# Attention and quantised FFN: products with v for two key tiles in one block, fp32 units moved to the other slots

**Profile.** How to read it: one execution, slowest core, us unless ns; L and a number is a source line. 1 busy time by engine, 2 the same in 40 slices (tenths; PEclk the granted TensorE clock), 3 DMA queues, 4 the chain that set the end, 5 groups by cost and what they waited for, 6 DMA issues and landing times.

```text
span 1180.2 us, 19518 instructions
## 1 busy us (share of the span) xinstructions
PE 1063.8 (90%) x5578; PEld 448.8 (38%) x5578; DVE 835.7 (71%) x1143; ACT 763.9 (65%) x1474; POOL 632.7 (54%) x681
## 2 busy tenths in 40 slices
PE   3488999999999999999999999999999999999732
PEld 2243434444444444344344444344344444423121
DVE  2457677877768778687868778687878787788332
ACT  1217787767667777667767777667777777777600
POOL 2836262647556575557556575557576576521233
PEclk9998999999999999999999999999999999999965
DMA  3203133332414343242414333232424342320120
GB/s 109 93 32 108 28 90 86 90 109 59 107 47 126 73 118 81 75 109 56 111 49 126 73 113 86 68 104 63 113 57 123 74 126 57 105 78 20 56 64 18
DMA packets 95364, 96.78 MB, mean 82 GB/s; under 512 B 15554, under 2 KB 90946, under 8 KB 95298
## 3 DMA queue, kind: packets, MB, share of 16 engines
q1 hardware_dynamic: 93346, 94.47, 28.9%
q10 hardware_dynamic: 1952, 1.58, 0.5%
HBM read 27.27 MB, written 8.91 MB: 31 GB/s over the span
## 4 chain that ended last, share of the span: by engine, by line
PE 76%; DVE 9%; issue 7%; ACT 4%; POOL 2%; DMA 2%; POOLq 0%; DVEq 0%; ACTq 0%; SPq 0%
PE y_acc L902 19%; PE scoresT L869 17%; PE scores L884 15%; PE shared L855 13%; PE shared L846 10%; DVE rowmax L702 3%; ACT probs L572 3%; DVE f_amax L767 2%; PE shared L829 1%; DVE f L684 1%; PE shared L839 1%; DVE y_recip L755 1%; DMA xn<-in_L_attn_x_dram 1%; PE shared L833 1%; DMA yT<-recips 1%
## 5 line engine op out<-in xcount | busy, mean ns | idle before, releaser
L702 DVE TENSOR_REDUCE rowmax<-scores 128x2 f32<-128x1024 f32 x512 | 620.2, 1220 | 161.8 <-PE scores L884 159.1
L572 ACT ACTIVATE probs<-scoresT 128x512 f32<-128x512 f32 x1024 | 597.4, 601 | 182.8 <-PE scoresT L869 160.1
L869 PE MATMUL scoresT<-q_stack,k_stack 98*128 98x512 bf16 x1024 | 389.5, 385 | 27.2 <-ACT probs L572 23.9
L884 PE MATMUL scores<-k_stack,q_stack 96*128 96x512 bf16 x1024 | 309.1, 383 | 2.9 <-DVE rowmax L702 2.7
L902 PE MATMUL y_acc<-probs,v_ones 128*17 128x512 f32 x2048 | 271.9, 603 | 1.7 <-ACT y_quad L601 1.7
L869 PEld LDWEIGHTS scoresT<-q_stack,k_stack 98*128 98x128 bf16 x1024 | 98.0, 97 | 250.1 <-ACT probs L572 183.9
L884 PEld LDWEIGHTS scores<-k_stack,q_stack 96*128 96x128 bf16 x1024 | 100.8, 99 | 99.3 <-DVE rowmax L702 7.7
L548 ACT ACTIVATE qk<-shared,bqk 128x256 f32<-128x256 f32 x128 | 61.1, 477 | 76.7 <-PE shared L846 76.7
L505 POOL TENSOR_TENSOR parts<-qk,sin_sb 128x512 f32<-128x512 f32 x32 | 41.0, 1281 | 119.0 <-ACT qk L548 119.0
L502 POOL TENSOR_TENSOR parts<-qk,cos_sb 128x512 f32<-128x512 f32 x32 | 46.6, 1458 | 94.8 <-ACT qk L548 94.8
L464 POOL TENSOR_TENSOR parts<-qk,parts 128x1024 bf16<-128x1024 f32 x32 | 68.3, 2137 | 53.5 <-ACT parts L586 53.5
(11 more groups left out here) (80 smaller groups left out, 898.4 us busy)
## 6 DMA issues: line engine op xcount, KB each, us to landing
q_stack<-parts SPq DMA_DIRECT2D x192, 128.0 KB
k_stack<-parts SPq DMA_DIRECT2D x192, 128.0 KB
xn<-in_L_attn_x_dram SPq DMA_DIRECT2D x17, 512.0 KB, 7.7
y_raw<-y_quad SPq DMA_DIRECT2D x128, 64.0 KB
yT<-recips SPq DMA_DIRECT2D x32, 256.0 KB
x<-in_L_attn_x_dram SPq DMA_DIRECT2D x15, 512.0 KB, 3.8
out_dram<-f SPq DMA_DIRECT2D x15, 512.0 KB, 4.7
q_stack<-maxparts SPq DMA_DIRECT2D x128, 4.0 KB, 1.7
```

Source lines behind the costliest of these rows:

```text
L572: nc.scalar.activation(probs[:, h % 8, kt, :], scoresT[kt % 2][:, :], ACT.Exp, scale=SCALE).then_inc(exp_done, 1)
L702: nc.vector.tensor_reduce(rowmax[:, g % 2, col:col + 2], scores[pair][:, :, :], AX.X, ALU.max).then_inc(rowmax_done, 1)
L869: nc.tensor.matmul(scoresT[kt % 2][:, :], k_stack[:, parity(b), h, kt * P:(kt + 1) * P], q_stack[:, parity(b), h, :], start=True, stop=Tru ...
L884: last = nc.tensor.matmul(scores[pair][:, u, :], q_stack[0:ROWS, parity(b), h, qt * P:(qt + 1) * P], k_stack[0:ROWS, parity(b), h, :], sta ...
```

**Timings so far.**

| | before |
|---|---|
| median of three runs | 1180.92 us |
| the profiled execution's own time | 1181.99 us |
| its span | 1180.2 us |
| PE (TensorE matmul) busy | 1063.8 us, 90% |
| DVE (VectorE) busy | 835.7 us, 71% |
| ACT (ScalarE) busy | 763.9 us, 65% |
| POOL (GpSimd) busy | 632.7 us, 54% |
| chain that ended last: PE's share | 76% |
| of it products with v / transposed scores / row scores | 19% / 17% / 15% |
| mean granted TensorE clock | 0.971 of full |

**Computes.**

```python
def reference(x, wq_w, wq_b, wk_w, wk_b, wv_w, wv_b, wo_w, wo_b, rhs):
    h = _layernorm(x)
    q, k, v = (_split_heads(h @ w + b) for w, b in ((wq_w, wq_b), (wk_w, wk_b), (wv_w, wv_b)))  # 16 heads of 16
    q, k = _rope(q, k)
    attn = softmax(einsum('bhqd,bhkd->bhqk', q, k) * 16 ** -0.5)
    x = x + (einsum('bhqk,bhkd->bhqd', attn, v) -> (B, T, D)) @ wo_w + wo_b
    # FFN: both operands are quantised to int8, rows by their largest magnitude
    f = _layernorm(x)
    acc = int8(f / f_scale) @ int8(rhs / rhs_scale)
    return x + acc * f_scale * rhs_scale
```

**Change tried.** The products with v of key tiles 0 and 1 are made in one block in slot kt = 1 of a quad, and those of tiles 2 and 3 in slot kt = 3; slots kt = 0 and 2 have none. The 16 fp32 units of a batch (q, k, v, wo) go two by two, at A and E, to those slots with none. Transposes and FFN stay in the slots with products. The order inside a slot changes on TensorE and ScalarE, position C goes, the two copies of `xqT` become one, and some stages move by a slot.

```diff
--- before.py
+++ after.py
@@ -51,7 +51,7 @@
 
 
 LOAD_X, LN1_STATS, LN1_APPLY = -37, -34, -27
-ROPE_Q, ROPE_K = -20, -17
+ROPE_Q, ROPE_K = -21, -17
 TAKE_PART = ((-17, -14), (-13, -12))
 REST = ((-15, -13), (-12, -12))
 STACK = ((-14, -13), (-12, -11), (-10, -10))
@@ -60,22 +60,22 @@
 SCALE_Y = 27
 PUT_MAX = -2
 LOAD_RES, ADD_BO = 28, 30
-LN2_REUSE, LN2_FIRST, LN2_SECOND, LN2_APPLY = 31, 34, 35, 36
+LN2_REUSE, LN2_FIRST, LN2_SECOND, LN2_APPLY = 31, 33, 35, 36
 QUANT_MAX, QUANT_ROUND = 39, 40
-FINAL_ADD, STORE = 43, 44
-BIAS_SLOT = -23
+FINAL_ADD, STORE = 44, 45
+BIAS_SLOT = -24
 RHS_SLOT = -12
 
-A, C, E = range(3)
+A, E = range(2)
 UNITS = (
-    [("xT", 0, -24, A), ("xT", 1, -24, E)]
-    + [("q", n, -21 + n // 2, (A, E)[n % 2]) for n in range(4)]
-    + [("k", n, -19 + n, E) for n in range(4)]
-    + [("v", n, -12 + n, E) for n in range(3)] + [("v", 3, -9, A)]
+    [("xT", 0, -25, A), ("xT", 1, -25, E)]
+    + [("q", n, -24 + n // 2 * 2, (A, E)[n % 2]) for n in range(4)]
+    + [("k", n, -20 + n // 2 * 2, (A, E)[n % 2]) for n in range(4)]
+    + [("v", n, -12 + n // 2 * 2, (A, E)[n % 2]) for n in range(4)]
     + [("maxT", g, 4 * g - 3, A) for g in range(QUADS)]
-    + [("wo", n, *at) for n, at in enumerate(((33, E), (34, E), (35, A), (35, E)))]
-    + [("xqT", 0, 41, C)]
-    + [("ffn", 0, 42, A), ("ffn", 1, 42, E)]
+    + [("wo", n, 32 + n // 2 * 2, (A, E)[n % 2]) for n in range(4)]
+    + [("xqT", 0, 41, E)]
+    + [("ffn", 0, 43, A), ("ffn", 1, 43, E)]
 )
 FIRST, END = LOAD_X, 16 * (B - 1) + STORE + 1
 LOOP_FROM, LOOP_TO = 1, 6
@@ -552,13 +552,8 @@
                     wait(act, maxrow_loaded, b, lambda c: 16 * MROWS * (4 * c + n))
                     nc.scalar.mul(maxparts[:, 0, :], shared[0:4 * TT, 0:P], -1.0).then_inc(max_rounded, 1)
                 elif name == "xqT":
-
-                    nc.scalar.copy(xqT[:, 0, :], shared[:, :].bitcast(BF16)[:, 0:T])
-
-            def rest_of_xqT(s, r):
-                found = unit_at(s, r, C)
-                if found is not None and found[0] == "xqT":
-                    nc.scalar.copy(xqT[:, 1, :], shared[:, :].bitcast(BF16)[:, T:2 * T]).then_inc(shared_free, 1)
+                    nc.scalar.copy(xqT[:, :, :].rearrange("p k t -> p (k t)"),
+                                   shared[:, :].bitcast(BF16)).then_inc(shared_free, 1)
 
             def exp(s, r, kt):
                 h = s % H
@@ -599,15 +594,13 @@
                         wait(act, pv_done, b, lambda c: 4 * c + g + 1)
                         wait(act, y_gathered, b, lambda c: 16 * 5 * (2 * c + g // 2))
                         nc.scalar.copy(y_quad[:, g % 2, :], y_acc[:, :]).then_inc(y_moved, 1)
+                unit(s, r, A)
                 exp(s, r, 1)
-                unit(s, r, A)
                 take_parts(s, r, 0)
                 exp(s, r, 2)
-                unit(s, r, C)
                 take_parts(s, r, 1)
+                unit(s, r, E)
                 exp(s, r, 3)
-                rest_of_xqT(s, r)
-                unit(s, r, E)
 
             slots(act, slot)
 
@@ -885,22 +877,24 @@
                                             k_stack[0:ROWS, parity(b), h, :], start=True, stop=True)
                 last.then_inc(scores_full, 1)
 
-            def products_with_v(s, r, late):
+            def products_with_v(s, r):
                 g, kt, offset = quad_step(s)
+                if kt % 2 == 0:
+                    return
                 b = batch_at(s, r, offset)
 
-                if b is None or late != (kt == 0):
+                if b is None:
                     return
-                if kt < 2:
-
-                    wait(pe, exp_done, b, lambda c: 64 * c + 16 * (g + 1) - (TT - 1 if kt == 0 else 0))
-                if kt == 0:
+                if kt == 1:
+
+                    wait(pe, exp_done, b, lambda c: 64 * c + 16 * (g + 1))
 
                     wait(pe, y_moved, b, lambda c: 4 * c + g)
-                for j in range(4):
-                    h = 4 * g + j
-                    last = nc.tensor.matmul(y_acc[LANE * j:LANE * j + VW, :], v_ones[:, parity(b), kt, h, :],
-                                            probs[:, h % 8, kt, :], start=(kt == 0), stop=(kt == TT - 1))
+                for t in (kt - 1, kt):
+                    for j in range(4):
+                        h = 4 * g + j
+                        last = nc.tensor.matmul(y_acc[LANE * j:LANE * j + VW, :], v_ones[:, parity(b), t, h, :],
+                                                probs[:, h % 8, t, :], start=(t == 0), stop=(t == TT - 1))
                 if kt == TT - 1:
                     last.then_inc(pv_done, 1)
 
@@ -909,17 +903,15 @@
                     pe.wait_ge(bias_loaded, BIASES)
                 if r is None and s == RHS_SLOT:
                     turn_rhs()
+                row_scores(s, r, 0)
                 transposed_scores(s, r, 0)
-                row_scores(s, r, 0)
+                products_with_v(s, r)
+                unit(s, r, A)
                 transposed_scores(s, r, 1)
-                products_with_v(s, r, False)
-                unit(s, r, A)
+                row_scores(s, r, 1)
                 transposed_scores(s, r, 2)
-                row_scores(s, r, 1)
-                products_with_v(s, r, True)
-                unit(s, r, C)
+                unit(s, r, E)
                 transposed_scores(s, r, 3)
-                unit(s, r, E)
 
             slots(pe, slot)
```

**Effect.** The kernel now needs 3.5% more time.

The changed kernel has a median of 1222.88 us over four runs (1217.96 to 1227.54) against 1180.88 us before: ratio 1.035, 95% interval 1.033 to 1.0369. It is 42 us slower. The profiled execution took 1217.96 us, its span is 1216.2 us.

The account below looks back on a forecast made before the run. TensorE was taken to bound the kernel; savings and costs summed as 26 - 10 + 13 + 5 - 16 - 2 = 16 us cautiously, about 35 us at best. The middle, 26 us, gave 1155 us, between 1130 and 1178.

Parts of the forecast that it names:

- The price of a block's border: Products with v on TensorE: about 0.20 us of each 1.07 us block is entering and leaving the column groups.
- The 0.08 us: Merged block with v: part of each 0.20 us border expected lost where a column group takes new weights, leaving 16 us.
- this border time comes back as span: Blocks with v, halved: 128 fewer borders save 26 us, 16 us after the allowance for new weights.
- the turn of the transposed scores' buffer: Slots with a block: buffer turns in 1.03 us against 0.86 us, losing 0.2 us or more some five times a batch, about 16 us.
- units behind a scores product: Units formerly right behind a block or small transpose mostly follow a scores product: 0.1 us saved eight times a batch, 13 us.
- maxT and xqT apart: Moving maxT and xqT apart takes away a wait worth a few us, entered as 5 us in the sum.
- a moved unit starts as soon as TensorE comes to it: Moved units on TensorE: assumed without a term of its own; the sum prices no new wait for `shared`.
- The rival to the slower side: ScalarE's uneven slots stall TensorE 0.3 us in each of 256 slots, time about 1190 us; chance of slower 0.09.
- The last batch one slot later: End of the run: the last batch stores one slot later, costing 1 to 2 us, entered as 2 us.

**Why the prediction was wrong.**

The forecast was 1155 us, between 1130 and 1178, and faster; measured were 1222.9 us against 1180.9.

**The main cause.** The moved units waited for `shared`, the one PSUM buffer that all of them use, because VectorE and GpSimd had other work in front of what frees or feeds it. The FFN units came into the slot in which VectorE scales y: 1.90 us of waiting per batch. The transposes of x came one slot closer to the LayerNorm that feeds them: 1.01 us per batch. Letting VectorE empty the buffer before it scales y brought the kernel from 1222.9 to 1191.7 us, and applying that LayerNorm two slots earlier as well brought it to 1179.3 us, below the time before. The same two edits gave the kernel before only 4 us (1177.1), so the waits were the change's own. They also leave nothing of the forecast gain: with the edits in both, the changed kernel is not faster than the one before (medians 1179.3 and 1177.1 us, with ranges that overlap).

**The price of a block's border, 0.20 us: right.** In the kernel after, a merged block stands between the starts of two transposed scores, at 634.55 and 636.71 us, 2.16 us apart; less the 0.22 us of the first, it costs 1.94 us, where two single blocks cost 2 x 1.07 = 2.14 us. So 0.20 us go with each pair. The 0.08 us that the prediction allowed for the second key tile's weights did not appear: the 16 products of the long block follow each other without a gap, though it loads weights in its middle. The Trainium skill, "TensorEngine Tiling (Array Packing)", section "Key Properties", says that changing the tiling mode, not just the tile, drains TensorE. By that rule fewer changes of mode are what saves, and the trace agrees: a border costs 0.20 us, a second set of tiles in the same mode nothing.

**That this border time comes back as span (16 us of the sum): failed.** With the blocks merged and nothing else changed, the kernel took 1199.5 us, 19 us more than before. While TensorE runs 1.84 us of products with v it makes no scores, ScalarE idles 1.06 us there, and TensorE then waits for exponentials 68 times in 900 us where it waited 29 times. In a batch of the loop the products with v then take 1.0 us less and the scores 1.8 us more. With the two collisions repaired, merged and split blocks take the same time, 1179.3 and 1179.4 us: 6.4 us gained in the loop, 8.3 us lost at the end of the run. What stops for everybody else during the block had no price in the prediction.

**That the turn of the transposed scores' buffer costs 0.2 us five times a batch, 16 us: right for the kernel after, but not all of it new.** Five times a batch the last two of three transposed scores start 0.42 us apart instead of 0.22. The kernel before already has three such places (0.56, 0.42 and 0.42 us), so the change adds about 0.3 us a batch, some 4 us.

**That units behind a scores product save 0.1 us, 13 us in all: failed.** In a batch of the loop six of the 16 fp32 units take 0.97 us from start to start and ten 0.86 to 0.90, before and after alike; in sum they take 14.5 us both times. The units that come behind a wait for `shared` are among the slow ones.

**That maxT and xqT apart take away a wait worth 5 us: right.** It was 0.44 us a batch, 5.6 us from 150 to 1050 us, and is gone.

**That a moved unit starts as soon as TensorE comes to it: this is the step that failed most.** The sum has no term for a new wait for `shared`. The prediction looked at what precedes a unit on TensorE and not at who empties the buffer before it. Besides the two collisions, with both units of a pair at A and E, 0.86 us of scores between them is all that VectorE has to empty it; once a batch a second v unit waits 0.52 us and a second wo unit 0.36 us, and a q unit waits 0.23 us for the copy of xqT. In sum the waits for `shared` are 49.4 us (150 to 1050 us) where they were 5.6. With the moves and the new order inside a slot, blocks as before, the kernel took 1208.6 us, 28 us more than before; with the two collisions repaired it took 1179.4 us.

**The rival to the slower side: wrong engine, and a wrong sum.** It was that ScalarE's uneven slots stall TensorE for 0.3 us in each of 256 slots, at 1190 us. These terms give 77 us on top of the 1155 us forecast, 1232 us; that this is near the measured time is luck. In the loop ScalarE is not what grew. In a batch without the end of a loop round TensorE idles 0.57 us for exponentials in the kernel before and in the kernel after. In all, these waits fell from 17.7 to 10.0 us (150 to 1050 us), mainly because the four at the ends of rounds shrank: each was 2.5 to 2.8 us before and is 0.8 to 1.1 us after. The likelier rival was in the diff: each stage that moves by a slot meets, 16 slots further on, another stage on the same engine. SCALE_Y at 27 and the FFN at 43 could have been seen without a trace, and the scaling in front of a buffer that TensorE needs next could have been priced from the trace of the kernel before, where it takes 1.2 us.

**The last batch one slot later, 1 to 2 us: not what the end of the run costs.** From the transposes of `xq` of the 13th batch to the end, the kernel after needs 7.1 us more. With the units moved and the blocks as before it needs 2.9 us less than the kernel before, so in this order it is the merging that costs there, 10.0 us. In the old order the merging costs 2.5 us there. With the collisions repaired, from these transposes of the 13th batch to those of the 15th it is 100.8 us with merged blocks and 91.9 us with split ones: 3.8 us of the difference are waits for exponentials, and up to 5 us, by an estimate from the granted clocks of 0.92 and 0.97, the lower clock.

**What to carry to other kernels.**

In a software pipeline that repeats every N slots, write down for each moved stage which stages share its slot modulo N on every engine, and in which order each engine's program has them; an engine that runs its program in order holds a shared buffer for as long as what stands in front. A border saved on the busiest engine is worth its time only if the work it used to separate did not cover somebody else's turn: price the longest stretch in which that engine feeds nobody, and the time between two users of a single buffer. And price the first and last batches apart from the loop, since other engines bound them.

**What the hardware showed that was not expected.**

The end of a round of the hardware loop costs less in the new order. Before, a batch that holds it is 4.2 us longer than one that does not (68.8 and 64.6 us), in the kernel after 1.3 us (68.9 and 67.6), with the blocks split as well (69.1 and 67.8). Before, ScalarE comes late by 2.16 us and TensorE stands still for 2.46 us:

```profile
610.87 0.60 ACT L572 ACTIVATE probs<-scoresT 128x512 f32<-128x512 f32 x1 [2.16 <-issue]
...
611.53 0.39 PE L869 MATMUL scoresT<-q_stack,k_stack 98*128 98x512 bf16 x1 [2.46 <-ACT probs L572]
...
614.11 1.91 PE L846 MATMUL shared<-xnT,wk_sb 128*128 128x256 f32 x4
```

Then the k unit takes 1.91 us where it takes 1.03 elsewhere, at the lower of TensorE's two clocks (1.2 instead of 2.4 GHz): from 612.75 to 616.16 us the granted clock is 0.50. In the kernel after TensorE idles 0.79 us there at 624.63, and from 400 to 900 us the granted clock is 1.00. The Trainium skill, "TensorE: Matmul & The Clock Gate", section "Part 1: The HAM clock gate", describes a gate that sets the clock by how busy TensorE has been; the trace agrees, as the low stretch begins 1.2 us behind 2.46 us of standing still. Shorter waits did it only at times: in the kernel after, two of the twelve waits of 1.9 us in front of a k unit (at 264.63 and 947.01 us) end in about 3.4 us at 0.50. Why ScalarE is late at the loop's end in one order and less so in the other was not tried. Four batches of the loop hold the end of a round; at 2.9 us each this hides about 12 us of what the change costs.

The four runs of the kernel after, 1217.96, 1222.22, 1223.54 and 1227.54 us, had mean granted clocks of 0.969, 0.966, 0.963 and 0.960: its spread of 0.8% goes with the clock, where the four runs of the kernel before that stand beside them lie within 0.1%.
